# One block for the norm and the gates of a recurrent unit, with transposes placed between halves of the first two steps' gates

### Which function is being tuned?

```python
def _layernorm(x, axis=-1, eps=1e-05):
    m = jnp.mean(x, axis=axis, keepdims=True)
    v = jnp.var(x, axis=axis, keepdims=True)
    return (x - m) / jnp.sqrt(v + eps)

def _L0_attn_ref(x, W_in, b_in, W_gate, b_gate, forget_lambda):
    ...
    input_gate = jnp.einsum('btd,ed->bte', x, W_in) + b_in
    recurrence_gate = jnp.einsum('btd,ed->bte', x, W_gate) + b_gate
    alpha = jnp.exp(-C * jax.nn.softplus(forget_lambda) * jax.nn.sigmoid(recurrence_gate))
    beta = jnp.sqrt(1.0 - alpha ** 2 + 1e-06)
    xbeta = beta * jax.nn.sigmoid(input_gate) * x
    return _linear_scan(alpha, xbeta)
```

### What was edited?

The two blocks become one, with one set of tiles. x is loaded in eight DMAs of two tiles: one pair, the small vectors, the second pair, the identity, two pairs, both weights, and then the other four pairs. ScalarE and VectorE compute the decay first; VectorE then normalizes all four lots, and goes on with the steps. TensorE transposes lot 0, and then does the gates of step 0 and step 1 in halves of two chunks, with lots 1, 2 and 3 transposed between the halves. Before each half it waits until all lots transposed so far are copied out. ScalarE copies a lot behind each half's tanh and exponentials. Steps 2 to 7 are as before. The body of the removed function is left out here.

```diff
--- before
+++ after
-def normalized_transpose(nc, name, x_rows, ident_dram, x, xT, xn_rows=None, prefetch=None, prepare=None):
...
 def rg_lru(nc, x_in, x_out, w_in, b_in, w_gate, b_gate, forget, ident_dram):
@@ -244,16 +106,22 @@
         beta = st.sb("beta", [P, DC, STEP])
         gated = st.sb("gated", [P, 2, STEP])
         h = [st.sb(f"h{s}", [P, DC, STEP]) for s in range(2)]
-        w_loaded = st.sem("w_loaded")
-
-        def load_weights(sp):
-            for dst, src in ((lam, forget), (bi, b_in), (bg, b_gate), (ident, ident_dram),
-                             (wi, w_in.rearrange("(c p) e -> p c e", p=P)),
-                             (wg, w_gate.rearrange("(c p) e -> p c e", p=P))):
-                sp.dma_start(dst[:], src).then_inc(w_loaded, 16)
-
-        normalized_transpose(nc, "lru_ln", x_in.rearrange("(i p) d -> i p d", p=P), ident_dram, x, xT,
-                             prefetch=load_weights)
+
+        LOT = 4
+        LOTS = NT // LOT
+        xn = [st.sb(f"xn{s}", [P, LOT, D]) for s in range(2)]
+        minus_half = st.sb("minus_half", [P, LOT])
+        eps = st.sb("eps", [P, LOT])
+        stats = st.sb("stats", [P, 2, LOT, 6])
+        mean_var = st.sb("mean_var", [P, 2, LOT, 2])
+        var_eps = st.sb("var_eps", [P, 2, LOT])
+        rstd = st.sb("rstd", [P, 2, LOT])
+        xT_ps = st.ps("xT_ps", [P, 2, D])
+        x_in_tiles = [st.sem(f"x_in_tiles{k}") for k in range(NT // 2)]
+        (w_loaded, small_loaded, ident_loaded, const_set, stats_done, stats_seen, aggr_done, eps_added, rstd_done, xn_done,
+         xT_full, xT_read) = (st.sem(n) for n in (
+             "w_loaded", "small_loaded", "ident_loaded", "const_set", "stats_done", "stats_seen", "aggr_done", "eps_added",
+             "rstd_done", "xn_done", "xT_full", "xT_read"))
         gates_ps = st.ps("gates_ps", [P, DC, 2, STEP])
         back_ps = st.ps("back_ps", [P, 2, D])
         stored = st.sem("stored")
@@ -272,11 +140,25 @@
         back_full = st.sem("back_full")
         added = st.sem("added")
         out_rows = x_out.rearrange("(i j p) d -> i p j d", p=P, j=JT)
-        LOADS = 6
+        in_tiles = x_in.rearrange("(i p) d -> p i d", p=P)
 
         with st.block() as block:
             @block.sync
             def _(sp):
+                def load_x(k):
+                    sp.dma_start(x[:, 2 * k:2 * k + 2], in_tiles[:, 2 * k:2 * k + 2]).then_inc(x_in_tiles[k], 16)
+
+                load_x(0)
+                for dst, src in ((lam, forget), (bi, b_in), (bg, b_gate)):
+                    sp.dma_start(dst[:], src).then_inc(small_loaded, 16)
+                load_x(1)
+                sp.dma_start(ident[:], ident_dram).then_inc(ident_loaded, 16)
+                for k in (2, 3):
+                    load_x(k)
+                for dst, src in ((wi, w_in), (wg, w_gate)):
+                    sp.dma_start(dst[:], src.rearrange("(c p) e -> p c e", p=P)).then_inc(w_loaded, 16)
+                for k in range(4, NT // 2):
+                    load_x(k)
                 with sp.Fori(0, STEPS) as i:
                     sp.wait_ge(added, 2 + JT * (i + 1))
                     sp.dma_start(out_rows[i], x[:, bass.ds(i * JT, JT)]).then_inc(stored, 16)
@@ -284,10 +166,19 @@
 
             @block.tensor
             def _(pe):
-                pe.wait_ge(w_loaded, 16 * LOADS)
-
-                def gates(i):
-                    for e in range(DC):
+                def transpose_xn(i):
+                    for j in range(LOT):
+                        n = LOT * i + j
+                        pe.wait_ge(xn_done, n + 1)
+                        if n > 1:
+                            pe.wait_ge(xT_read, n - 1)
+                        for c in range(DC):
+                            mm = nc.tensor.transpose(xT_ps[:, j % 2, c * P:(c + 1) * P], xn[i % 2][:, j, c * P:(c + 1) * P],
+                                                     ident[:])
+                        mm.then_inc(xT_full, 1)
+
+                def gates(i, chunks=range(DC)):
+                    for e in chunks:
                         pe.wait_ge(gates_read, DC * i + e + 1)
                         for g, w in enumerate((wi, wg)):
                             for c in range(DC):
@@ -305,8 +196,16 @@
                                                      h[s][:, e, j * P:(j + 1) * P], ident[:])
                         mm.then_inc(back_full, 1)
 
+                HALF = DC // 2
+                pe.wait_ge(ident_loaded, 16)
+                transpose_xn(0)
+                pe.wait_ge(w_loaded, 16 * 2)
                 for i in range(2):
-                    gates(i)
+                    for half in range(2):
+                        pe.wait_ge(xT_read, LOT * (2 * i + half + 1))
+                        gates(i, range(HALF * half, HALF * (half + 1)))
+                        if 2 * i + half + 1 < LOTS:
+                            transpose_xn(2 * i + half + 1)
                 with pe.Fori(0, (STEPS - 2) // 2) as k:
                     for s in range(2):
                         gates(2 * k + s + 2)
@@ -317,19 +216,25 @@
             @block.scalar
             def _(act):
                 act.sem_inc(gates_read, DC)
-                act.wait_ge(w_loaded, 16 * LOADS)
+                act.wait_ge(small_loaded, 16 * 3)
                 nc.scalar.activation(half_bi[:], bi[:], ACT.Copy, scale=0.5).then_inc(act_chain, 1)
                 nc.scalar.activation(half_bg[:], bg[:], ACT.Copy, scale=0.5).then_inc(act_chain, 1)
 
                 nc.scalar.activation(sp_tmp[0][:], lam[:], ACT.Abs).then_inc(act_chain, 1)
                 act.wait_ge(act_chain, 3)
                 nc.scalar.activation(sp_tmp[1][:], sp_tmp[0][:], ACT.Exp, scale=-1.0).then_inc(exp_done, 1)
-                act.wait_ge(decay_done, 1)
-
-                def gate(i, s):
+
+                def move_xn(i):
+                    for j in range(LOT):
+                        n = LOT * i + j
+                        act.wait_ge(xT_full, n + 1)
+                        nc.scalar.activation(xT[:, :, n * P:(n + 1) * P], xT_ps[:, j % 2].rearrange("p (c t) -> p c t", c=DC),
+                                             ACT.Copy).then_inc(xT_read, 1)
+
+                def gate(i, s, chunks=range(DC)):
 
                     act.wait_ge(h_done, DC * (i + 1))
-                    for e in range(DC):
+                    for e in chunks:
                         act.wait_ge(gates_full, DC * i + e + 1)
                         nc.scalar.activation(th_g[:, e % 2], gates_ps[:, e, 1], ACT.Tanh,
                                              bias=half_bg[:, e:e + 1], scale=0.5).then_inc(act_chain, 1)
@@ -340,17 +245,27 @@
                         nc.scalar.activation(alpha[s][:, e], th_g[:, e % 2], ACT.Exp, bias=decay[:, e:e + 1],
                                              scale=decay[:, e:e + 1]).then_inc(alpha_done, 1)
 
-                def step(i, s):
-                    if not isinstance(i, int) or i + 1 < STEPS:
-                        gate(i + 1, 1 - s)
+                def root(i, s):
                     act.wait_ge(h_done, 2 * DC + DC * i)
                     for e in range(DC):
                         act.wait_ge(om_done, DC * i + e + 1)
                         nc.scalar.activation(beta[:, e], one_minus[s][:, e], ACT.Sqrt,
                                              bias=eps6[:]).then_inc(beta_done, 1)
 
-                gate(0, 0)
-                lookahead_pairs(act, STEPS, step, 2)
+                HALF = DC // 2
+                move_xn(0)
+                act.wait_ge(decay_done, 1)
+                for i in range(2):
+                    for half in range(2):
+                        gate(i, i, range(HALF * half, HALF * (half + 1)))
+                        if 2 * i + half + 1 < LOTS:
+                            move_xn(2 * i + half + 1)
+                root(0, 0)
+                with act.Fori(0, (STEPS - 2) // 2) as k:
+                    for j in (1, 2):
+                        gate(2 * k + j + 1, 1 - j % 2)
+                        root(2 * k + j, j % 2)
+                root(STEPS - 1, 1)
 
             @block.vector
             def _(dve):
@@ -363,6 +278,8 @@
 
                 dve.sem_inc(added, 2)
                 dve.sem_inc(h_done, 2 * DC)
+                nc.vector.memset(minus_half[:], -0.5).then_inc(const_set, 1)
+                nc.vector.memset(eps[:], EPS).then_inc(const_set, 1)
                 link(nc.vector.memset(eps6[:], 1e-6))
 
                 dve.wait_ge(exp_done, 1)
@@ -417,6 +334,33 @@
                     if not first:
                         add(i - 1)
 
+                def statistics(i):
+                    for j in range(LOT):
+                        n = LOT * i + j
+                        if n % 2 == 0:
+                            dve.wait_ge(x_in_tiles[n // 2], 16)
+                        if i > 1 and j == 0:
+                            dve.wait_ge(rstd_done, i - 1)
```

(29 more changed lines are left out.)

### What does the profiler show before the change?

The page is one execution under the profiler, slowest core; times in us unless marked ns, Lnnn a source line. Parts: engine busy times, 40 slices in busy tenths (PEclk is TensorE's granted clock), DMA queues, the critical chain, the costliest instruction groups (busy, mean ns, idle before and its releaser), DMA issues. The chain is left out here.

```text
span 2009.2 us, 38201 instructions
## 1 busy us (share of the span) xinstructions
PE 1757.9 (87%) x13196; PEld 1093.2 (54%) x13196; DVE 975.6 (49%) x1878; ACT 650.4 (32%) x1181; POOL 458.9 (23%) x566
## 2 busy tenths in 40 slices
PE   6994958999999914999969999978979999999987
PEld 5882431222222213888856766743444458888866
DVE  5566977888888444222225555536654211111111
ACT  3561432777777812322211111102221012222211
POOL 1001224244444411410012122100011112332332
PEclk9996986999999956999979999989989999999989
DMA  3013899588885349643121111004251036485652
GB/s 128 11 42 144 291 289 156 95 133 130 132 132 91 43 144 328 206 152 107 45 76 41 38 47 38 31 22 153 93 195 51 21 116 188 106 237 149 170 117 37
DMA packets 141471, 237.29 MB, mean 118 GB/s; under 512 B 24096, under 2 KB 70104, under 8 KB 140752
## 3 DMA queue, kind: packets, MB, share of 16 engines
q1 hardware_dynamic: 103216, 167.49, 32.0%
q0 software_dynamic: 18784, 43.40, 9.6%
q10 hardware_dynamic: 19392, 25.43, 3.6%
HBM read 166.04 MB, written 69.57 MB: 117 GB/s over the span
## 5 line engine op out<-in xcount | busy, mean ns | idle before, releaser
L2002 PEld LDWEIGHTS moe_gu_ps<-moe_xsT,moe_wgu 128*128 128x128 f32 (+1 forms) x3104 | 359.2, 188 | 44.6 <-issue 43.3
L2002 PE MATMUL moe_gu_ps<-moe_xsT,moe_wgu 128*128 128x128 f32 (+1 forms) x3104 | 362.3, 276 | 4.5 <-issue 3.8
L1006 DVE TENSOR_REDUCE xatt_neg_max<-xatt_s_ps 128x1 f32<-128x512 f32 x512 | 318.6, 684 | 57.7 <-PE xatt_s_ps L932 57.3
L1065 ACT ACTIVATE xatt_probs<-xatt_s_ps 128x1024 f32<-128x1024 f32 x256 | 250.9, 1020 | 94.3 <-PE xatt_s_ps L949 94.2
L2249 DVE TENSOR_TENSOR moe_act_t<-moe_gate,moe_gu_ps 128x128 f32<-128x128 f32 (+1 forms) x194 | 55.4, 287 | 284.6 <-ACT moe_gate L2077 284.6
L2010 PE MATMUL moe_y_ps<-moe_wd,moe_act_t 128*128 128x512 f32 (+1 forms) x388 | 182.4, 601 | 6.6 <-DVE moe_act_t L2249 6.6
L2077 ACT ACTIVATE moe_gate<-moe_gu_ps 128x128 f32<-128x128 f32 (+1 forms) x194 | 53.6, 276 | 390.1 <-PE moe_gu_ps L2002 390.0
L2300 POOL DMA_INDIRECT moe_ring<-moe_xn,moe_slot_token x92 | 88.7, 965 | 184.6 <-ACT moe_xs L2066 52.6
L932 PE MATMUL xatt_s_ps<-xatt_k,xatt_q 102*128 102x512 bf16 x320 | 110.1, 386 | 1.4 <-DVE xatt_neg_max L1006 0.6
L2010 PEld LDWEIGHTS moe_y_ps<-moe_wd,moe_act_t 128*128 128x128 f32 (+1 forms) x388 | 68.6, 193 | 64.1 <-issue 38.9
L932 PE MATMUL xatt_s_ps<-stacks_k,stacks_q 102*128 102x512 bf16 x192 | 76.3, 440 | 27.4 <-DMA xatt_ident<-in_ident 24.9
(11 more groups left out here) (267 smaller groups left out, 2658.0 us busy)
## 6 DMA issues: line engine op xcount, KB each, us to landing
moe_wd<-in_moe_w_down SPq DMA_DIRECT2D x24, 512.0 KB, 7.4
moe_wgu<-in_moe_w_gate SPq DMA_DIRECT2D x16, 704.0 KB, 4.8
moe_wgu<-in_moe_w_up SPq DMA_DIRECT2D x16, 704.0 KB, 6.7
y_rows<-moe_y SPq DMA_DIRECT2D x37, 256.0 KB, 2.2
v_aug<-xproj_v_out SPq DMA_DIRECT2D x8, 1024.0 KB, 5.1
moe_xn<-moe_ring ACTq DMA_DIRECT2D x8, 1024.0 KB, 7.0
k_parts<-xproj_part ACTq DMA_DIRECT2D x16, 384.0 KB, 6.4
q_parts<-xproj_part ACTq DMA_DIRECT2D x16, 384.0 KB, 3.6
```

What stands on the lines that cost most here:

```text
L1006: nc.vector.tensor_reduce(neg_max[g % 2][:, j:j + 1], s1_ps[:, bank], AX.X, ALU.max, negate=True).then_inc(max_done, 1)
L1065: nc.scalar.activation(probs[:, u % 4], s2_ps[:, u % 2], ACT.Exp).then_inc(exp_done, 1)
L2002: mm = nc.tensor.matmul(gu_ps[0:size, m, g * P:(g + 1) * P], wgu[s][:, g, c, at:at + size], xsT[:, c], start=(c == 0), stop=(c == DC - 1))
```

### How long did it take before?

| what | value |
|---|---|
| device time, median of 3 runs | 2008.52 us (2007.1 to 2011.79) |
| the profiled execution, its own time | 2010.97 us |
| its span in the trace | 2009.2 us |
| TensorE (PE) busy | 1757.9 us, 87% |
| VectorE (DVE) busy | 975.6 us, 49% |
| ScalarE (ACT) busy | 650.4 us, 32% |
| GpSimd (POOL) busy | 458.9 us, 23% |
| PE, DVE, ACT busy in the first 180 us | 132.72, 104.42, 84.91 us |

### Did it help?

New time over old: 1.0018, so close to no change.

| | before | changed |
|---|---|---|
| median of 16 runs | 2011.26 us | 2014.07 us |
| ratio, 95% interval | | 1.0018 (1.0011 to 1.0026) |
| span of the profiled execution | 2009.2 us | 2010.2 us |
| first gates of step 0 on TensorE | 32.74 us | 21.31 us |
| first gates of step 2 on TensorE | 60.44 us | 62.89 us |

The changed kernel is slower by 0.18%, about 3.6 us (2.2 to 5.2 us). The ratio is taken run against run; the two medians lie 2.8 us apart. In the two traces the unit ends 2.46 us later, while the whole spans differ by 1.0 us only: what follows the unit is the same program in both, and took between 1833.6 and 1838.5 us in the eight traces of this document. The runs of one kernel spread over some 8 us, so where a step of one or two us is at stake, the trace of the unit decides, and the medians stand beside it.

A forecast was written before the change was run, and what follows sets the result against it. TensorE's unbroken stretch was taken as the bound: gates near 23.0 us plus 12.7 us of lots give 35.7 against 32.74, so 3.0 us slower. Predicted 2011.5 us, range 2005 to 2016.

The forecast's parts named there:

- What bounds the end: TensorE's unbroken stretch from 32.7 us to the last step's gates sets the end; the effect is its shift.
- The start of the first gates: Ahead of step 0: statistics at 12.0 us, first transposes about 18.4, lot 0 about 4.6 us, gates near 23.0.
- The lots in the stretch: Three lots moved into TensorE's stretch, copies exposed with two buffers: about 4.2 us a lot, 12.7 us in all.
- The clock: TensorE's stretch with the moved lots: the prediction gave no term for a fall of the clock.
- The sum: Gates at 23.0 plus lots 12.7 make 35.7 us against 32.74: 3.0 us slower, nothing later giving it back.
- The forecast's other side: Small loads early, copies hidden, 2.5 us a lot, chain 1.5 us sooner: unit 6.6 us earlier, 2005 us; faster 0.17.

### Why the time came near the forecast, and which steps missed

The forecast was 3.0 us slower; measured were 3.6 us (2.2 to 5.2), and 2.46 us at the end of the unit in the traces. It came near because misses of opposite sign cancelled, and that is luck. The forecast time of 2011.5 us stood on a median before of 2008.52 us from three runs; sixteen gave 2011.26, so the shift is what to compare.

**The main cause.** Before, all 16 tiles were transposed in time in which TensorE had nothing else to do. The change starts the gates 11.43 us earlier (21.31 against 32.74 us), but puts three lots of transposes (a lot is four tiles) into the stretch in which TensorE is the limit, and each holds it up for 3.95 us, 11.88 in all. Of a lot TensorE is busy for 2.15 us; the rest are two pauses for ScalarE's copies, 1.12 us because ScalarE comes to the first copy only behind tanh and exponential of the last chunk and there are but two PSUM buffers, and 0.69 us because the next half waits for all copies, though it reads none of the columns just copied. The pauses bring a third cost, a spell at half clock, 1.68 us; starting again behind each lot takes 0.3 us more. Together: -11.43 + 11.88 + 2.0 = +2.45 us. The proof: with four PSUM buffers for the transposes and without the wait for all copies ahead of each half, the same order of work took 2002.65 us, 0.30% (0.21 to 0.39%) below the kernel before, and the unit ended 8.55 us earlier than in the changed kernel; a lot then cost 1.75 us.

**What bounds the end: right.** The forecast said that TensorE's unbroken stretch sets the end and that every us of shift passes through. Step 2's gates moved by 2.45 us, the transposes behind the last gates by 2.45, the next stage by 2.46.

**The start of the first gates: the decay chain was named, its cost put too high.** The forecast let the statistics start at 12.0 us behind the decay chain (the small operations on VectorE for the decay of alpha), and the gates at 23.0. They started at 10.87 and 21.31. The table load that I put behind the small loads ran at 0.81 us, ahead of ScalarE's wait for them; the chain then began at 6.38 us. From its first transpose the first lot took 4.2 us to its gates, not the 4.6 of the forecast; but this was the one execution, of those with two buffers, in which the last transposes ran faster (the 16 took 3.48 us, elsewhere 3.81). A repetition of the unaltered change took 4.54 us, as did the runs with the chain moved, with the pauses filled and without the waits, so the forecast's 4.6 was sound. With the chain moved behind the first normalization the gates started 3.7 us earlier, so the chain did cost start time; but the unit ended only 1.8 us earlier, as the first half of step 0, its first eight matmuls 3.54 us long instead of 1.80, took back 1.9.

**The lots in the stretch: right in mechanism, 0.8 us too high.** Forecast 12.7 us in all with the copies exposed (three times its 4.2 us are 12.6), measured 11.88, 3.95 to 3.97 us a lot. The transposes alone were priced at 2.1 us a lot from the lengths of single operations; these overlap, and with nothing to wait for a lot took 1.75 us.

**The clock: the step that was missing.** The forecast priced all of the stretch at the full pace and had no term for pauses. One half took 8.69 us instead of 7.01, since the granted clock went to 0.50 from about 54.2 to 57.7 us. With useless transposes laid into the pauses the clock stayed at 1.00 and the unit ended at 172.47 instead of 174.15 us; in a repetition of the unaltered change beside it there was a fall again, at 45 us, and the medians of ten runs each were 2009.89 us with the pauses filled and 2012.34 without. The Trainium skill's page "TensorE: Matmul & The Clock Gate" describes, in "A second HAM failure mode: psum-queue depth-cycling", a kernel whose short idle spells between groups of matmuls let the clock go back and forth. These traces agree in that the pauses of 1.12 and 0.69 us around each lot came ahead of a fall; the clock fell once in each, and came back. Restarts behind the lots cost another 0.3 us.

**The sum.** Start 1.7 us and lots 0.8 us too pessimistic, clock and restarts 2.0 us too optimistic: 3.0 forecast against 2.45 found.

**What the placement itself did.** With one block but all lots ahead of the gates, the unit ended at 172.24 us; with the lots between the halves and the pauses filled at 172.47. So without the clock fall the placement is worth nothing either way, and with it costs 1.9 us: 12 us of earlier gates are handed back as 11.9 us of held-up stretch. The forecast's other side, a lot costing 2.5 us, needed the copies hidden; with two buffers and the waits as they are they could not be. Its earlier start did come in the main: the statistics began 1.1 us sooner than forecast, where it had 1.5.

**What stays open.** The runs' ratio of the change was 1.0018 (1.0011 to 1.0026) at first and 1.0008 (0.9999 to 1.0018) when it was repeated; the traces of its two executions ended the unit 2.5 and 4.3 us later than the one of before. The 1.8 us between these two executions come from the first gates of step 0, whose first eight matmuls took 3.54 us in the one and 1.80 in the other. They took as long in two of the seven traces of kernels with one block; what decides it is open. That the pauses bring the clock's fall rests on one trace of each kernel. The kernel before had a fall of its own, from about 27.2 to 30.6 us, among the transposes ahead of its first gates; what it adds to their start at 32.74 us was not measured.

### What carries over to other kernels?

Work that is moved out of a lead-in into the stretch of the limiting engine must cost there less than the start gains: count with it the waits for the engine that empties its buffers, at the place in that engine's order where the emptying stands. Wait only for what the next operation reads, and borrow buffers that are idle in that phase; here this turned 0.18% slower into 0.30% faster. And put a price on pauses of about a us in a matmul stretch: beside their own length they can bring a spell at half clock.

### What did the runs show of the hardware?

- TensorE's clock fell to 1.2 GHz though no pause between 21 and 54 us was longer than 1.12 us. With only the 0.69 us pauses gone it did not fall in the profiled execution (1.00 from 20 to 64 us), nor with all of them filled. In the kernel before it fell too, to 0.50 from about 27.2 to 30.6 us, between transposes that waited for VectorE and ScalarE.
- The same first eight matmuls took 1.80 us in one execution of the changed kernel and 3.54 us in another, though they began 4.21 and 4.54 us behind the first transpose. With the pauses filled they began 4.54 us behind it as well and took 1.80, so that distance does not decide it.
- The granted clock is shown as 1.00 from the start of the trace, yet in the kernel before 128x128 transposes took 0.25 us each at 13.74 us and 0.13 us at 147.70, and the slow first matmuls just named stand under 1.00 too. Ahead of the first recorded change, the length of an operation tells the pace in these traces, not that column.
- A table load of ScalarE takes 1.28 us here, and the operation behind it started 1.30 us after the load did (14.97 to 16.27 us in the kernel before). In the changed kernel it ran at 0.81 us, ahead of ScalarE's wait for the small loads. The page "ScalarE: Activation LUTs" of the Trainium skill, in "What ACT_TABLE_LOAD costs", gives about 1283 ns for it; the trace agrees.
